# Attention scores, keys and values as plain fp32 products on two 64-row halves of the array, in pairs of sequences

### Which function is being tuned?

```python
def _L0_attn_ref(x, w_qkv, w_out, b_out):       # x: (128, 128, 64), 4 heads of 64
    q, k, v = jnp.split(x @ w_qkv.T, 3, axis=-1)
    q, k, v = (heads(q), heads(k), heads(v))
    dots = jnp.einsum('bhid,bhjd->bhij', q, k) * SCALE
    attn = jax.nn.softmax(dots, axis=-1)
    out = jnp.einsum('bhij,bhjd->bhid', attn, v)
    out = out.transpose(0, 2, 1, 3).reshape(b, n, INNER)
    return out @ w_out.T + b_out

h = _L0_tok_ref(x, ...)
h = h + _L0_attn_ref(_layernorm(h), ...)
h = h + _L0_ffn_ref(_layernorm(h), ...)
```

### What was edited?

Transposed x is kept once per half (xt), copied out by one instruction; block diagonals, high and low parts and the instructions that made them are gone. Scores, keys and values are fp32 products with 64 rows of contraction, alternating between rows 0 to 63 and 64 to 127 of the array. Bank S0 now holds heads 0 and 2 of a pair of sequences, bank S1 heads 1 and 3, so a pair's four products fill both banks. The order of parts on the engines is new.

```diff
 # TensorE
-            def dots(s, b, par, a):
-                q = b % 2
-                if b == 0:
+            def dots(pair, first, par, a):
+                if first == 0:
                     ge(pe, s_z, a + 1)
-                ge(pe, s_exp, s - 1)
-                for p in range(2):
-                    last = pe.matmul(S[q][:, 2 * p * T:2 * p * T + 2 * T], z[p][par][:, b * T:b * T + T],
-                                     xdiag[par][:, b, :, :], start=True, stop=True)
+                ge(pe, s_exp, 2 * pair)
+                for q in range(2):
+                    tok = (first + q) * T
+                    for r, half in enumerate(HALVES):
+                        last = pe.matmul(S[r][:, 2 * q * T:2 * (q + 1) * T], xt[par][half:half + C, tok:tok + T],
+                                         z[par][half:half + C, :, tok:tok + T], start=True, stop=True)
                 last.then_inc(pe_dots, 1)
...
+            def turn_normalised(g, r, ahead):
+                pe.wait_ge(s_xn, g + 1)
+                if ahead:
+                    ge(pe, s_n2, g + 2)
+                for b in range(GB):
+                    last = pe.transpose(M[1][:, b * T:b * T + T], xn[r][:, b, :, :], ident[:])
+                last.then_inc(pe_d, 1)
+
+            def keys(g, r, ahead):
...
+                pe.wait_ge(s_xt, g + 1)
+                if ahead:
+                    ge(pe, s_h0, g + 2)
+                for p, half in enumerate(HALVES):
+                    last = pe.matmul(M[1 - p][:], m_w[half:half + C, p * 2 * C:(p + 1) * 2 * C],
+                                     xt[r][half:half + C, :], start=True, stop=True)
+                last.then_inc(pe_z, 1)
+
+            def values(g, r):
+                pe.wait_ge(s_z, g + 1)
+                for b in range(GB):
+                    q, m = b % 2, b // 2
+                    half = HALVES[q]
+                    last = pe.matmul(M[q][:, m * HEADS * C:(m + 1) * HEADS * C],
+                                     xt[r][half:half + C, b * T:b * T + T], n_w[half:half + C, :],
+                                     start=True, stop=True)
+                last.then_inc(pe_u, 1)
+
             def step(k, par):
                 a, opp = k - 2, 1 - par
 
                 if live(a):
-                    dots(4 * a, 0, par, a)
...
+                    dots(2 * a, 0, par, a)
                 if live(a - 1):
-                    turn(4 * a - 1, 1)
                     weigh(4 * a - 2, 2, opp, a - 1)
+                    weigh(4 * a - 1, 3, opp, a - 1)
+                if live(k):
+                    masses(k, par)
+                    gather(k, par)
+                if live(k - 1):
+                    turn_normalised(k - 1, opp, live(k))
...
                 if live(a):
                     turn(4 * a, 0)
+                    dots(2 * a + 1, 2, par, a)
                     turn(4 * a + 1, 1)
+                if live(k):
+                    project(k, par)
                 if live(a):
                     weigh(4 * a, 0, par, a)
+                if live(k - 1):
+                    keys(k - 1, opp, live(k))
...
                 if live(a):
                     weigh(4 * a + 1, 1, par, a)
+                    turn(4 * a + 2, 0)
+                if live(k - 1):
+                    values(k - 1, opp)
+                if live(a):
+                    turn(4 * a + 3, 1)
...
 # ScalarE
+            def exps(pair, r):
+                ge(act, s_nmax, 2 * pair + r + 1)
+                for q in range(2):
+                    if r == 0:
+                        ge(act, pe_t, 2 * pair + q - 1)
+                    for p in range(2):
+                        last = act.activation(prob[q][:, 2 * p + r, :], S[r][:, (2 * q + p) * T:(2 * q + p + 1) * T],
+                                              ACT.Exp, bias=nmax[r][:, q, p:p + 1])
+                    if r == 1:
+                        last.then_inc(s_exp, 1)
...
+            def take_normalised(g, r):
+                act.wait_ge(pe_d, g + 1)
+                ge(act, pe_dots, 2 * (g - 1))
+                act.copy(xt[r][:], M[1][:]).then_inc(s_xt, 1)
...
             def step(k, par):
                 a, opp = k - 2, 1 - par
 
                 if live(a):
-                    exps(4 * a, 0)
...
+                    exps(2 * a, 0)
+                if live(k - 1):
+                    take_normalised(k - 1, opp)
                 if at(k, NG + 1):
                     scale_x(0, opp)
                 if live(a):
-                    exps(4 * a + 1, 1)
-                if live(a):
+                    exps(2 * a, 1)
                     take_turned(4 * a, 0)
...
                     take_turned(4 * a + 1, 1)
...
+                    exps(2 * a + 1, 0)
+                    exps(2 * a + 1, 1)
+                if live(k - 1):
+                    take_keys(k - 1, opp)
                 if live(a):
                     take_turned(4 * a + 2, 0)
+                if live(k - 1):
+                    take_values(k - 1, opp)
+                if live(a):
+                    take_turned(4 * a + 3, 1)
...
 # VectorE
+            def maxima(pair, r):
+                ge(dve, pe_dots, pair + 1)
+                ge(dve, s_exp, 2 * pair)
+                dve.tensor_reduce(nmax[r][:], S[r][:].rearrange("p (q h j) -> p q h j", q=2, h=2), AX.X, ALU.max,
                                   negate=True).then_inc(s_nmax, 1)
...
             def step(k, par):
                 a, opp = k - 2, 1 - par
 
                 if live(a):
-                    maxima(4 * a, 0)
...
+                    maxima(2 * a, 0)
+                    maxima(2 * a, 1)
                 if live(a - 1):
-                    sums(4 * a - 3, 1)
...
+                    sums(4 * a - 2, 2)
+                    divide(4 * a - 2, 2, 2 * a - 2)
+                if live(k):
+                    own_mass(k, par)
                 if live(a - 1):
...
+                    sums(4 * a - 1, 3)
+                    divide(4 * a - 1, 3, 0)
...
+                if live(k):
+                    scale_gathered(k, par)
...
+                if live(k):
+                    average(k, par)
+                if live(a):
+                    maxima(2 * a + 1, 0)
+                    maxima(2 * a + 1, 1)
+                if live(k):
+                    mean(k, par)
                 if live(a):
                     sums(4 * a, 0)
...
                     divide(4 * a, 0, 2 * a - 1)
...
+                if live(k):
+                    variance(k, par)
+                if live(a):
+                    sums(4 * a + 1, 1)
+                    divide(4 * a + 1, 1, 0)
...
                 if live(k + 1):
                     relation(k + 1, opp)
                 if live(k):
...
+                    normalise(k, par)
```

More of the change, by code:

```diff
@@ L103, in build_program @@
         wo = sb("wo", [DH, HEADS, C])
[L104 to L107, removed]
+        m_w = sb("m_w", [128, HEADS * C])
+        n_w = sb("n_w", [128, HEADS * C])
         w1_f = sb("w1_f", [128, E, H])
@@ L144, in build_program @@
         xn = ring("xn", [T, GB, 2, C])
-        xdiag = ring("xdiag", [128, GB, 2, T])
-        xs = ring("xs", [128, GT], F32R)
-        z = [ring(f"z{p}", [128, GT]) for p in range(2)]
+        xt = ring("xt", [128, GT])
+        z = ring("z", [128, 2, GT])
         u = ring("u", [T, GB, HEADS, C + 1])
-        nmax = ring("nmax", [T, HEADS])
+        nmax = ring("nmax", [T, 2, 2])
         prob = ring("prob", [T, HEADS, T])
@@ L198, in build_program @@
         s_emb, s_table, s_e0, s_n0, s_nrm0 = (sem(n) for n in ("emb", "tabled", "e0", "n0", "nrm0d"))
-        s_fold, s_split, s_w1 = sem("fold"), sem("split"), sem("w1split")
-        s_fixed, s_emb_chain, s_split_hi = sem("fixed"), sem("emb_chain"), sem("split_hi")
+        s_fold, s_folded, s_w1 = sem("fold"), sem("folded"), sem("w1split")
+        s_fixed, s_emb_chain = sem("fixed"), sem("emb_chain")
         s_b2z, s_w_in_zero = sem("b2z"), sem("w_in_zero")
@@ L209, in build_program @@
                                     "h", "hsum", "nmean", "xc", "sq", "vsum", "var", "rstd", "xn", "base_h"))
-        (pe_d, s_xdiag, s_xhi, s_xs, pe_z, s_z, pe_u01, pe_u23, s_u01, s_u23) = (
-            sem(f"a_{n}") for n in ("pe_d", "xdiag", "xhi", "xs", "pe_z", "z", "pe_u01", "pe_u23", "u01", "u23"))
+        (pe_d, s_xt, pe_z, s_z, pe_u, s_u02, s_u13) = (
+            sem(f"a_{n}") for n in ("pe_d", "xt", "pe_z", "z", "pe_u", "u02", "u13"))
         (pe_dots, s_nmax, s_exp, pe_t, s_pt, pe_v, s_rden, s_on, s_attn, s_h1) = (
@@ L321, in _ @@
             for r in range(2):
-                pool.memset(xdiag[r][:], 0.0)
                 pool.memset(u[r][:, :, :, C:C + 1], 1.0)
-            for w in (m_lo, n_lo):
-                pool.memset(w[:].bitcast(F32), 0.0)
             pool.memset(w1_lo[:].bitcast(F32), 0.0)
@@ L461, in _ @@
             for h in range(HEADS):
-                pe.matmul(S[0][:, h * C:h * C + C], qkv[:, h, :, :], qkv[:, HEADS + h, 0, :], start=True, stop=True)
```

(193 more changed lines are left out.)

70 lines of the change are left out of this document (3 added, 67 removed).

### Where does the old version spend its time?

One profiled execution on the slowest core, in us unless ns is written; L12 is line 12 of the kernel. 1 busy time (PEld: TensorE's weight loads), 2 busy tenths in 40 slices (PEclk: granted clock), 3 DMA queues, 4 the chain that ended last, 5 costly groups with the idle time before them and its releaser, 6 DMA issues.

```text
span 827.4 us, 28872 instructions
## 1 busy us (share of the span) xinstructions
PE 753.5 (91%) x9463; PEld 593.7 (72%) x9463; DVE 729.1 (88%) x1947; ACT 501.1 (61%) x1187; POOL 401.5 (49%) x729
## 2 busy tenths in 40 slices
PE   2599999999999999999998899999999999999996
PEld 2377787777877778777786577777777777777775
DVE  3578888888888888888877599999999999999997
ACT  0167777777777777777677555555555555555552
POOL 2536665666656666566665433343333343333321
PEclk9999999999999999999999799999999999999998
DMA  6221111211112111111100000000000000000000
GB/s 131 65 59 43 45 49 36 57 38 47 49 37 57 34 52 45 40 54 33 29 1 3 1 15 6 13 13 13 13 13 6 13 13 13 13 13 6 13 14 21
DMA packets 45871, 25.12 MB, mean 30 GB/s; under 512 B 23954, under 2 KB 41746, under 8 KB 45842
## 3 DMA queue, kind: packets, MB, share of 16 engines
q1 hardware_dynamic: 42914, 23.93, 11.0%
q10 hardware_dynamic: 2928, 0.81, 0.5%
HBM read 20.37 MB, written 4.36 MB: 30 GB/s over the span
## 4 chain that ended last, share of the span: by engine, by line
issue 29%; DVE 29%; PE 28%; ACT 8%; DVEq 3%; POOL 1%; DMA 1%; SPq 0%; ACTq 0%; POOLq 0%
PE psS L478 8%; PE psO L500 5%; DVE prod L919 4%; ACT prob L684 3%; DVE xs L1031 3%; PE psM L589 3%; DVE nmax L822 3%; DVE xs L1028 2%; ACT xdiag L714 2%; ACT xdiag L713 2%; PE psM L607 2%; PE psT L487 2%; PE psM L608 2%; PE psM L590 2%; DVE h L1049 2%
## 5 line engine op out<-in xcount | busy, mean ns | idle before, releaser
L753 ACT ACTIVATE hT<-psS,b_sb 128x512 f32<-128x512 f32 x256 | 168.7, 684 | 158.7 <-PE psS L624 158.5
L684 ACT ACTIVATE prob<-psS,nmax 128x128 f32<-128x128 f32 x512 | 146.4, 369 | 110.6 <-DVE nmax L822 107.1
L635 PEld LDWEIGHTS psO<-w_sb,hT 128*64 128x64 f32 x4096 | 130.3, 138 | 40.9 <-issue 28.6
L635 PE MATMUL psO<-w_sb,hT 128*64 128x64 f32 x4096 | 147.8, 226 | 0.8 <-DVE prod L919 0.8
L478 PE MATMUL psS<-xdiag,z 128*128 128x256 f32 x512 | 142.1, 400 | 0.0
L928 DVE TENSOR_REDUCE moe<-prod 128x64 f32<-128x512 f32 x128 | 135.5, 1059 | 0.3
L623 PE MATMUL psS<-xs,w_hi 128*128 128x512 f32 x256 | 116.0, 453 | 2.0 <-ACT hT L753 1.0
L822 DVE TENSOR_REDUCE nmax<-psS 128x4 f32<-128x512 f32 x128 | 87.8, 686 | 21.9 <-PE psS L478 21.8
L624 PE MATMUL psS<-xs,w_lo 128*128 128x512 f32 x256 | 102.4, 400 | 0.0
L478 PEld LDWEIGHTS psS<-xdiag,z 128*128 128x128 f32 x512 | 87.5, 190 | 13.1
L919 DVE TENSOR_TENSOR prod<-psO,wfull 128x512 f32<-128x512 f32 x128 | 87.4, 683 | 5.1 <-PE psO L635 2.7
(11 more groups left out here) (145 smaller groups left out, 1411.1 us busy)
## 6 DMA issues: line engine op xcount, KB each, us to landing
pe_rows<-table SPq DMA_DIRECT2D x128, 80.0 KB, 1.8
ids<-x_ids SPq DMA_DIRECT2D x32, 256.0 KB, 3.1
out<-yout SPq DMA_DIRECT2D x32, 128.0 KB, 2.0
w_f<-w ACTq DMA_DIRECT2D x2, 256.0 KB
qkv<-w_qkv SPq DMA_DIRECT2D x2, 192.0 KB, 3.8
w_sb<-w ACTq DMA_DIRECT2D x1, 256.0 KB
table<-emb_tab SPq DMA_DIRECT2D x1, 160.0 KB, 3.5
x_int<-x_ids SPq DMA_DIRECT2D x1, 64.0 KB, 1.9
```

The lines of the kernel that those rows point to most:

```text
L635: last = pe.matmul(Y[b % 2][t:t + 64, e * C:e * C + C], hT[opp][:, e, b * T + t:b * T + t + 64], w2_sb[:, e, :], start=True, stop=True)
L684: last = act.activation(prob[q][:, h, :], S[q][:, h * T:h * T + T], ACT.Exp, bias=nmax[q][:, h:h + 1])
L753: act.activation(hT[par][:, e, :], L[e % 2][:], ACT.Gelu, bias=b1_sb[:, e:e + 1]).then_inc(b_gelu, 1)
```

### How fast was the old version?

| what | before |
|---|---|
| median time of 3 runs | 827.38 us |
| span of the profiled execution | 827.4 us |
| TensorE busy (PE) over the span | 753.5 us, 91% |
| VectorE busy (DVE) | 729.1 us, 88% |
| ScalarE busy (ACT) | 501.1 us, 61% |
| GpSimd busy (POOL) | 401.5 us, 49% |
| granted TensorE clock, 60 to 500 us | 0.99 |

### Did it help?

Change in run time: +9.4%.

The changed kernel takes 904.87 us (median of 4 runs, 904.65 to 907.69) against 826.88 us before (825.12 to 828.83): 1.0941 times as long, with a 95% interval of 1.0909 to 1.0973. The profiled execution of after has a span of 902.9 us.

The account below looks back on a forecast made before the run. The prediction took one serial loop through TensorE, VectorE and ScalarE to bound each step: 15.4 us, 2.35 more than 13.04, in 30 full steps, 70 us, expert loop unchanged. It forecast 895 us, between 858 and 925.

Parts of the forecast that it names:

- the second maxima would stand behind projection and average: VectorE's second maxima wait for the average, this for the projection, this on TensorE for the second scores; two maxima 1.4 us.
- the exponentials' second half would wait: On ScalarE, behind the 0.65 us copy of the normalised x, whose transposes wait for VectorE's own mass; exponentials 1.15 us.
- The round: Closed loop of one step through TensorE, VectorE and ScalarE, first maxima to next: 15.4 us against 13.04 before.
- The serial sum: Durations of all parts on one step's loop through the three engines, added up to 15.4 us.
- the normalised x: VectorE's part after the relation, the last before the next first maximum, counted at 1.2 us per step.
- the exponentials: ScalarE's part between its copy of the normalised x and the second scores, counted at 1.15 us per step.
- the relation: VectorE's part between the last division and the normalised x, counted at 1.15 us per step.
- TensorE would get some 2 us free per step: Scores of a pair take what one sequence took, about 1.1 us, freeing some 2 us of TensorE per step.
- TensorE set the pace before the change: In the attention loop before, TensorE busy 417 of 440 us sets the pace, VectorE close behind at 376 us.
- The condition set for it: Products on the two array halves overlap; if not, the loop grows by another 1 us per step.
- The way to the other side: Waits overlap better, TensorE keeps setting the pace with 2 us less per step: 767 us; faster by over 0.5%: chance 0.09.

### Why was the prediction right?

The main cause of the outcome is the new order of the parts, which ties VectorE, TensorE and ScalarE into one serial round per step. With the changed products kept and four parts moved on ScalarE and VectorE, the kernel took 827.0 us instead of 904.9, the time of the kernel before (0.9993 of it, 0.9958 to 1.0027).

- That the second maxima would stand behind projection and average, and these behind the second scores, held. In the trace of after VectorE's count waits 119.1 us for the projection between 60 and 500 us. With the projection alone moved ahead of the second scores the kernel took 845.3 us.
- That the exponentials' second half would wait, through a copy and transposes, for VectorE's own mass, held too. With that copy alone moved behind them it took 835.7 us.
- The round was read as 15.4 us per step, 2.35 us more than before, and 895 us were predicted. The steps took 15.71 us on average, but as a mix: 14.79 us where the clock held and about 16.37 us where it fell. The serial sum was 0.6 us too long, and this is a balance of errors both ways. Too long were the normalised x (read as 1.2 us from the kernel before, 0.68 us after) and the exponentials (read as 1.15 us; the transposes behind them wait for the first two only, 0.64 us). Too short was the relation (read as 1.15 us, 1.92 us after), and the transposes of one sequence's probabilities, 0.66 us between the exponentials and the second scores, were left out.
- The term that was missed is TensorE's clock: scores, transposes and projection on the round were summed at the full-clock durations of the kernel before. In the long steps the clock fell to half after TensorE had idled in two waits, and a pair's scores took 2.0 us instead of 1.06. With transposes of the identity put into those waits, and nothing else changed, every step took 14.78 us and the kernel 877.95 us. So of 78 us of loss 27 are the clock and 50 the order with the clock held. The sum that was too long and the clock that was left out partly cancelled: that 895 us came so near 905 is in part luck.
- That TensorE would get some 2 us free per step was right: the scores of a step took 4.42 us before and 2.27 us after. The Trainium skill, page "TensorEngine Tiling (Array Packing)", section "Theoretical Speedup", gives up to twice the speed for a contraction of at most 64 rows; the trace agrees, with a factor of 1.95. This freed time ended as idle time of TensorE, since TensorE no longer set the pace.
- That TensorE set the pace before the change was read from its busy share (417 of 440 us) and is not the whole account. In the chain of waits of one step before, TensorE holds 6.3 of 13.04 us (256.4 to 262.6 us); the rest runs through maxima, exponentials, the copies of the block diagonal and the high and low parts of x:

```profile
253.33 0.69 DVE xs L1028
...
254.49 0.69 DVE xs L1031
```

- The condition set for it, that products on the two halves overlap, is supported and not proven. The score instructions start in twos 7 ns apart, so two run side by side; that the two lie on different halves no record says. It does not hang on alternating them: with the four products of a pair issued by half, two on one half and then two on the other, the pair took 1.14 us in the timeline of either kernel, and the kernel 907.6 us.
- The way to the other side, TensorE going on to set the pace at 767 us, did not come. Even with the four parts moved, and transposes of the identity in TensorE's remaining wait so that the clock held at 1.00, the kernel took 821.4 us (steps of 12.87 us). With the four parts moved alone, the chain of waits of one such step lies on TensorE for 7.9 us (254.34 to 256.49 and 258.85 to 264.59 us) and for most of the rest on VectorE, so a round through both still seems to hold it; no run tried this. What the products alone would gain in the old order was not tried; a pair there needs both banks, so the old order could not take them as they are.

### What carries over to other kernels?

Before a reordering is judged by the busy time that it saves, follow one item round the loop through every engine's list and add up the durations: a part that stands in a list behind a wait holds up everything behind it, and a step cannot be shorter than that round. Where the round leaves TensorE idle, allow for its parts at the half clock as well: here that was 27 of the 78 us. The cure can be a single block moved in one engine's list: here the move of one copy on ScalarE gave back 69 of 78 us.

### What did the runs show of the hardware?

- The granted clock fell to half although TensorE was busy 11 of 14.8 us of an undisturbed step, and though no idle stretch between its instructions in the step was longer than about 1.2 us. It did not fall in each step: of 25 steps between 60 and 460 us ten took 14.6 to 14.8 us and fifteen 16.2 to 16.4. Useless transposes in the two waits kept it up throughout and made the kernel 26.9 us faster.
- Four fp32 products with 64 rows of contraction and 256 columns, two on each half of the array, take as long as two with 128 rows (eight instructions in 1.06 us against four), whether the halves alternate or not (the pair takes 1.14 us in the timeline both ways). Pairs of instructions start 0.21 us apart, and with 128 rows single ones 0.22 us, so the gain is that two run side by side. The Trainium skill, page "TensorE: Matmul & The Clock Gate", section "The mechanism", says that matmuls keep the order of the program, and only weight loads of another row group are drawn ahead. By that rule, and with instructions of one half 0.21 us apart, a pair issued by half would take some 1.8 us (an estimate from these start times: seven distances and one instruction of 0.38 us); it took 1.14 us, so this trace does not agree with it, unless two instructions ran at once on one half, which no run rules out.
